# One unrolled front stage for the first attention of a two-layer decoder, with the values kept on chip

### What is the reference?

```python
x = _layernorm(x + _L0_attn_ref(x, ...))    # x: (4, 1024, 256), 16 heads of 16
# ... five more sublayers, which the change does not touch

def _L0_attn_ref(q, W_query, W_key, W_val, W_out):
    norm = 1.0 / np.sqrt(KEY_DIM)
    Q = jnp.einsum('bsd,hdk->hbsk', q, W_query)
    K = jnp.einsum('bsd,hdk->hbsk', q, W_key)
    V = jnp.einsum('bsd,hdv->hbsv', q, W_val)
    scores = norm * jnp.einsum('hbqk,hbnk->hbqn', Q, K)
    attn = jax.nn.softmax(scores, axis=-1)
    heads = jnp.einsum('hbqn,hbnv->hbqv', attn, V)
    return jnp.einsum('hbqv,hve->bqe', heads, W_out)
```

### What was edited?

The functions `load_tokens` and `attention_project` go away; their work stands in `attention`, in unrolled code, with no barrier ahead of the first maxima. X is loaded in 8 chunks, the weights after the first. TensorE turns chunk c+1, projects chunk c and its values, and from chunk 3 on also makes 8 score tiles for maxima per chunk. ScalarE copies the turns and the values; GpSimd makes the low part and writes the ones; VectorE makes the rest and takes the maxima. The values stay in SBUF, 17 columns per head (16 values and a one) in place of 32. The 12 pieces of units 0, 1 and 2 are loaded between the stores of parts. The steps after that change only in where they find the values.

```diff
-def attention(nc, a, q_parts, k_parts, v_rows, outs, room):
+def attention(nc, a, X, XT, ident, q_parts, k_parts, outs, room, spare):
...
+    FIRST = 2 * PER + 1
+    EARLY = NC - LEAD // (2 * PER)
+    ROW = H0 * (HD + 1)
+    FAR = QT + N // ROW
...
-        va = room[:, 0, :].rearrange("p (s k h d) -> p s k h d", s=SLOTS, k=KB, h=HG)
+        flat_spare = spare[:, :, :].rearrange("p u s -> p (u s)")
+        v_far = m.sb("v_far", [P, (NT - FAR) * ROW + HD])
+        regions = ((flat_spare[:, HALF // 2 * S:HALF * S], 0, QT), (room[:, 0, :], QT, FAR), (v_far[:, :], FAR, NT))
...
+        parts = flat_spare[:, 0:DEPTH * 3 * CH // 2].bitcast(BF16).rearrange("p (s l c) -> p s l c", s=DEPTH, l=3)
+        wv = flat_spare[:, DEPTH * 3 * CH // 2:2 * S].rearrange("p (k f) -> p k f", k=DT)
+        rest = spare[:, 2, :].rearrange("p (s c) -> p s c", s=DEPTH)
+        wqk = spare[:, 3, :].rearrange("p (o k f) -> p o k f", o=2, k=DT)
...
+        front = m.ps("front", [P, 4, CH])
+        scores_t, acc = front[:, 0:BANKS, :], front[:, BANKS, :]
+        pp, pv, tp = front[:, 0:DEPTH, :], front[:, DEPTH, :].rearrange("p (t d) -> p t d", t=2), front[:, DEPTH + 1, :]
...
+        def v_of(tile, first=0, size=ROW):
+            region, start = [(r, start) for r, start, end in regions if start <= tile < end][0]
+            return region[:, (tile - start) * ROW + first:(tile - start) * ROW + first + size]
...
+            def send_parts(c, o):
+                b, n = c * CH // S, c * PER + o
+                cols = slice(c * CH % S, c * CH % S + CH)
+                dst = (q_parts, k_parts)[o // DT][:, b * D + (o % DT) * P:b * D + (o % DT + 1) * P, cols]
+                sp.wait_ge(low_ready, n + 1)
+                sp.dma_start(dst.rearrange("l f t -> f l t"), parts[:, n % DEPTH, :, :]).then_inc(parts_kept[n % DEPTH], 16)
+            def wait_kept(chunks):
+                for s in range(DEPTH):
+                    sp.wait_ge(parts_kept[s], chunks * PER // DEPTH * 16)
+            sp.dma_start(ident[:, :], a["ident"]).then_inc(id_landed, 16)
+            for c in range(NC):
+                b, t = c * TPC // QT, c * TPC % QT
+                sp.dma_start(X[:, c * TPC:(c + 1) * TPC, :],
+                             a["x"][b, t * P:(t + TPC) * P, :].rearrange("(t p) d -> p t d", p=P)).then_inc(x_landed[c], 16)
+                if c == 0:
+                    for o, src in enumerate(("wq0", "wk0")):
+                        sp.dma_start(wqk[:, o, :, :], a[src].rearrange("(k p) f -> p k f", p=P)).then_inc(w_landed, 16)
+                    sp.dma_start(wv[:, :, :], a["wv0"].rearrange("(k p) f -> p k f", p=P)).then_inc(w_landed, 16)
+            for c in range(NC):
+                for o in range(PER):
+                    send_parts(c, o)
+                    n = c * PER + o
+                    if n == FIRST:
+                        wait_kept(2)
+                    if FIRST <= n < FIRST + 4:
+                        load(0, range((n - FIRST) * 3, (n - FIRST + 1) * 3))
+                    if FIRST + 4 <= n < FIRST + 16:
+                        for j in range((n - FIRST - 4) * 2, (n - FIRST - 3) * 2):
+                            load(1 + j // 12, [j % 12])
+                    if n == NC * PER - 3:
+                        send_top(0)
+            wait_kept(NC)
...
-            pool.memset(ks[STACK:P, :, :, :], 1.0).then_inc(ones_ready, 1)
+            for n, (region, start, end) in enumerate(regions):
+                size = (end - start) * ROW
+                pool.memset(region[:, 0:size].rearrange("p (h w) -> p h w", w=HD + 1)[:, :, HD], 1.0).then_inc(v_ones, 1)
+                pool.wait_ge(v_ones, 2 * n + 1)
+                pool.memset(region[:, size:size + HD], 1.0).then_inc(v_ones, 1)
+                pool.wait_ge(v_ones, 2 * n + 2)
+            for n in range(NC * PER):
+                pool.wait_ge(mid_ready, n + 1)
+                if n:
+                    pool.wait_ge(low_ready, n)
+                pool.tensor_tensor(parts[:, n % DEPTH, 2, :], rest[:, n % DEPTH, :], parts[:, n % DEPTH, 1, :],
+                                   ALU.subtract).then_inc(low_ready, 1)
+                if n % PER == PER - 1 and n // PER < SLOTS:
+                    pool.wait_ge(low_ready, n + 1)
+                    pool.memset(ks[STACK:P, n // PER, :, :], 1.0).then_inc(ones_ready, 1)
+                    pool.wait_ge(ones_ready, n // PER + 1)
...
-                if t % STEPS == 0:
-                    pe.wait_ge(v_landed[u % SLOTS], (u // SLOTS + 1) * 16)
                 for h in range(HG):
-                    mm = pe.matmul(acc[h * 32:(h + 1) * 32, :], va[:, u % SLOTS, kb, h, :],
+                    mm = pe.matmul(acc[h * 32:(h + 1) * 32, :], v_of(u // NG * KB + kb, (u % NG * HG + h) * (HD + 1), 2 * HD),
                                    probs[:, t % DEPTH, h, :], start=(kb == 0), stop=(kb == KB - 1))
                 mm.then_inc(pv_done, 1)
-            for n in range(LEAD):
-                slot = job_bank()
-                top_half(n, slot, 0)
-                top_half(n, slot, 1)
-            pe.wait_ge(ones_ready, 1)
+            def turn(c, pair):
+                n = c * 2 + pair
+                if pair == 0:
+                    pe.wait_ge(x_landed[c], 16)
+                if n:
+                    pe.wait_ge(turned_out, n)
+                for k in range(DT):
+                    for t in range(2):
+                        col = k * 2 * P + t * P
+                        mm = pe.transpose(tp[:, col:col + P], X[:, 2 * n + t, k * P:(k + 1) * P], ident[:, :])
+                mm.then_inc(turned, 1)
+            def project(c, o):
+                n = c * PER + o
+                if o == 0:
+                    pe.wait_ge(turned_out, (c + 1) * 2)
+                if n >= DEPTH:
+                    pe.wait_ge(rest_ready, n - DEPTH + 1)
+                for kk in range(DT):
+                    mm = pe.matmul(pp[:, n % DEPTH, :], wqk[:, o // DT, kk, (o % DT) * P:(o % DT + 1) * P],
+                                   XT[:, kk, c * CH:(c + 1) * CH], start=(kk == 0), stop=(kk == DT - 1))
+                mm.then_inc(p_ready, 1)
+            def project_values(c, t):
+                if t % 2 == 0 and c + t:
+                    pe.wait_ge(v_copied, c * DEPTH + t // 2)
+                col = c * CH + t * P
+                for kk in range(DT):
+                    mm = pe.matmul(pv[:, t % 2, :], XT[:, kk, col:col + P], wv[:, kk, :], start=(kk == 0), stop=(kk == DT - 1))
+                if t % 2:
+                    mm.then_inc(v_ready, 1)
+            pe.wait_ge(id_landed, 16)
+            turn(0, 0)
+            turn(0, 1)
+            pe.wait_ge(w_landed, 48)
+            for c in range(NC):
+                for o in range(PER):
+                    if o % 2 == 0 and c + 1 < NC:
+                        turn(c + 1, o // 2)
+                    project(c, o)
+                    project_values(c, o)
+                    if c >= EARLY:
+                        for n in range(2):
+                            top = (c - EARLY) * 2 * PER + o * 2 + n
+                            slot = job_bank()
+                            top_half(top, slot, 0)
+                            top_half(top, slot, 1)
+            pe.wait_ge(ones_ready, SLOTS)
+            pe.wait_ge(rest_ready, NC * PER)
+            pe.wait_ge(v_copied, NC * DEPTH)
...
+                if n == 0:
+                    for s in range(DEPTH):
+                        act.wait_ge(parts_kept[s], NC * PER // DEPTH * 16)
...
+            def keep_turn(n):
+                act.wait_ge(turned, n + 1)
+                act.copy(XT[:, :, n * 2 * P:(n + 1) * 2 * P], tp[:, :].rearrange("p (k t) -> p k t", k=DT)).then_inc(turned_out, 1)
+            def high(n):
+                act.wait_ge(p_ready, n + 1)
+                if n >= DEPTH:
+                    act.wait_ge(parts_kept[n % DEPTH], n // DEPTH * 16)
+                act.copy(parts[:, n % DEPTH, 0, :], pp[:, n % DEPTH, :]).then_inc(high_ready, 1)
+            def mid(n):
+                act.wait_ge(rest_ready, n + 1)
+                act.copy(parts[:, n % DEPTH, 1, :], rest[:, n % DEPTH, :]).then_inc(mid_ready, 1)
+            def keep_values(c, s):
+                act.wait_ge(v_ready, c * DEPTH + s + 1)
+                if c + s == 0:
+                    act.wait_ge(v_ones, 6)
+                for t in range(2):
+                    last = act.copy(v_of(c * TPC + s * 2 + t).rearrange("p (h w) -> p h w", w=HD + 1)[:, :, 0:HD],
+                                    pv[:, t, :].rearrange("p (h w) -> p h w", h=H0))
+                last.then_inc(v_copied, 1)
             act.wait_ge(warmed, 1)
             act.activation(warm[:, :], warm[:, :], ACT.Exp)
+            keep_turn(0)
+            keep_turn(1)
+            for c in range(NC):
+                for o in range(PER):
+                    if o % 2 == 0 and c + 1 < NC:
+                        keep_turn((c + 1) * 2 + o // 2)
+                    high(c * PER + o)
```

(99 more changed lines are left out.)

### Where does the old version spend its time?

How to read it: one execution, slowest core, us unless ns; L and a number is a source line. 1 busy time by engine, 2 the same in 40 slices (tenths; PEclk the granted TensorE clock), 3 DMA queues, 4 the chain that set the end, 5 groups by cost and what they waited for, 6 DMA issues and landing times. The chain is left out here.

```text
span 2782.8 us, 54091 instructions
## 1 busy us (share of the span) xinstructions
PE 2541.3 (91%) x22674; PEld 1580.6 (57%) x22674; DVE 1791.5 (64%) x3029; ACT 1338.5 (48%) x2182; POOL 305.3 (11%) x158
## 2 busy tenths in 40 slices
PE   6859999999999898999999999997989888889886
PEld 3402222222222374555558999995544686878785
DVE  3568888888887184332338999993697444545455
ACT  3306777777777664111115666664232243434343
POOL 0010000000000014000000000000203434232420
PEclk9959999999999999999999999998999799999998
DMA  3784242424220110000000000001002323232320
GB/s 122 223 121 55 38 58 36 62 32 62 32 32 2 30 46 31 1 1 0 1 1 1 1 1 1 1 1 35 0 1 96 106 71 97 75 99 73 102 78 18
DMA packets 118383, 127.94 MB, mean 46 GB/s; under 512 B 19715, under 2 KB 101254, under 8 KB 115590
## 3 DMA queue, kind: packets, MB, share of 16 engines
q1 hardware_dynamic: 118150, 124.57, 19.7%
HBM read 90.58 MB, written 33.55 MB: 45 GB/s over the span
## 5 line engine op out<-in xcount | busy, mean ns | idle before, releaser
L440 DVE TENSOR_REDUCE top<-scores 128x1 f32<-128x1024 f32 x512 | 602.7, 1218 | 124.4 <-PE scores L357 124.3
L423 ACT ACTIVATE XT<-scores_t 128x512 f32<-128x512 f32 x1024 | 552.9, 599 | 215.7 <-PE scores_t L368 202.9
L357 PE MATMUL scores<-ks,qs 96*128 96x512 bf16 x1024 | 362.7, 400 | 36.9 <-DMA ks<-k_parts 25.2
L368 PE MATMUL scores_t<-qs,ks 99*128 99x512 bf16 x1024 | 348.4, 384 | 7.5 <-ACT XT L423 4.6
L368 PEld LDWEIGHTS scores_t<-qs,ks 99*128 99x128 bf16 x1024 | 97.7, 97 | 324.2 <-ACT XT L423 237.5
L379 PE MATMUL acc<-XT 128*32 128x512 f32 x2048 | 273.6, 606 | 0.7 <-ACT XT L423 0.7
L948 DVE SCALAR_TENSOR_TENSOR early<-pu,bu,sg 128x512 f32<-128x512 f32 x64 | 48.1, 751 | 263.6 <-PE pu L875 263.6
L1063 ACT ACTIVATE early<-early,shift 128x1024 f32<-128x1024 f32 x128 | 147.1, 1149 | 142.4 <-DVE early L1077 142.0
L1166 PE MATMUL pgt<-ident,spare 128*128 128x128 f32 x1536 | 186.5, 279 | 6.7 <-DVE spare L1095 5.0
L931 ACT ACTIVATE sg<-pg,bg 128x512 f32<-128x512 f32 x64 | 44.0, 687 | 308.9 <-PE pg L875 308.9
L357 PEld LDWEIGHTS scores<-ks,qs 96*128 96x128 bf16 x1024 | 98.0, 99 | 160.1 <-DVE top L440 53.3
(11 more groups left out here) (313 smaller groups left out, 3837.3 us busy)
## 6 DMA issues: line engine op xcount, KB each, us to landing
qs<-q_parts SPq DMA_DIRECT2D x96, 128.0 KB, 6.9
ks<-k_parts SPq DMA_DIRECT2D x96, 128.0 KB, 7.5
v_rows<-v_out SPq DMA_DIRECT2D x32, 256.0 KB, 3.2
XT<-v_rows SPq DMA_DIRECT2D x16, 512.0 KB, 11.5
expert_slot<-in_b_up SPq DMA_DIRECT2D x4, 2048.0 KB, 7.8
expert_slot<-in_a_up SPq DMA_DIRECT2D x4, 2048.0 KB, 10.3
hot_d<-kept_xt SPq DMA_DIRECT2D x128, 64.0 KB, 2.0
expert_slot<-in_route_down SPq DMA_DIRECT2D x4, 2048.0 KB, 11.0
```

The costliest lines, as they stand in the source:

```text
L357: mm = pe.matmul(scores[:, slot, half * CH:(half + 1) * CH], qs[0:STACK, u % SLOTS, h, q * P:(q + 1) * P], ks[0:STACK, u % SLOTS, h, half ...
L368: pe.matmul(scores_t[:, n % BANKS, :], ks[0:ROWS, u % SLOTS, h, kb * P:(kb + 1) * P], qs[0:ROWS, u % SLOTS, h, qh * CH:(qh + 1) * CH], sta ...
L423: act.activation(probs[:, t % DEPTH, h, :], scores_t[:, n % BANKS, :], ACT.Exp, scale=float(HD) ** -0.5).then_inc(p_ready, 1)
L440: dve.tensor_reduce(top[:, n % TOPS:n % TOPS + 1], scores[:, slot, :], AX.X, ALU.max).then_inc(job_read, 1)
```

### What were the times without the change?

| what | before |
|---|---|
| time, median of 3 | 2788.57 us |
| time of the profiled execution | 2784.64 us |
| span of its profile | 2782.8 us |
| TensorE busy, share of the span | 2541.3 us, 91% |
| VectorE, ScalarE, GpSimd busy | 1791.5, 1338.5, 305.3 us |
| mean granted TensorE clock | 0.959 of full |
| granted clock at 150 to 175 and 175 to 200 us | 0.50 and 0.50 |
| TensorE busy in 300 to 400 us | 98.94 of 100 us |
| load of X, issue to landing | 4096 KB, 14.8 us |
| stores of parts, issue to landing | 384 KB each, 3.0 us (q) and 2.6 us (k) |

### Faster or slower?

The kernel now needs 2.7% less time.

The kernel after the change takes 2712.88 us (median of 4 runs, 2711.37 to 2714.97) against 2788.61 us before (2788.52 to 2789.05): ratio 0.9728, 95% interval 0.9714 to 0.9741, 75.7 us faster. The forecast was 2733 us with a range down to 2714.

What follows compares the result with a forecast made beforehand. PE's work was taken to bound the stretch before the steps: 130 us, plus 12 us start and 18 us stalls, put the first scores_t product at about 160 us, 55 us earlier; 2788.6 - 55 = 2733 us, range 2714 to 2756.

Steps and rivals of the forecast that it cites:

- only the stretch ahead of the steps changes: Before the attention's regular steps: only this changes; the first scores_t product starts 55 us earlier and later stages move with it.
- the maxima would hide beside the projections: Front stretch: maxima run beside projections of chunks 3 to 7; DVE's about 70 us hides behind PE's 130 us.
- priced the products for the maxima at full clock: PE, 80 half products of the maxima: 0.47 us each at low clock, by estimate half at full clock, 20 us.
- PE's work, put at 130 us: PE ahead of the steps: projections 63.1, values 28.9, turns 17.4 and half products of the maxima 20 us.
- the forecast start of the steps, 160 us: First scores_t product: starts at about 160 us, 55 us earlier than the 215.22 us of before.
- the wait for the first unit's keys, 25.2 us, off the path: PE ahead of the maxima: 25.16 us wait for ks leaves the path, as three units load while later chunks are projected.
- the start and the stalls at 12 + 18 us: Front stretch: some 12 us for the first eighth of X and the weights, plus 18 us for stalls.
- The rival of the prediction: Two parts buffers' loop sets the pace: 14 us per pair of blocks, 224 us for 16, kernel about 2800; slower 0.03.
- the prediction's bound was 3.8 us: POOL's low part in the rival's loop: 3.8 us, its price for twice that size.
- the prediction took 8: Stores of parts in the rival's loop: a store behind queued loads takes some 8 us.
- the 25 us of waiting for keys: Maxima in the kernel before: clock at 0.50 after PE's idle time, 25.16 us of waiting for ks from DRAM.

### Why the direction was right and the time was outside the range

**The cause of the gain.** Work that the old kernel did one after the other ahead of the attention's steps now runs side by side, so that the first product of the steps (the first transposed scores) starts at 138.4 instead of 215.2 us. That is 76.8 us, against 75.7 us in the measured times. With the 40 maxima taken behind the projections that start moved later by 26.4 us (kernel 2735.1 us), and by a further 12.8 us with the loads of queries and keys for the first three units (a unit is a batch with four heads) behind the projections too (2748.7 us).

The latter kernel has projections, wait and maxima one behind the other like the old one, and its trace accounts for the other 37.6 us: its projections start 33.5 us earlier (10.0 against 43.5 us), take 1.4 us less, and the wait for keys behind them is 2.7 us shorter. The 33.5 us ahead of the projections are three things in the two traces. The first turn (the transposition of two tiles of tokens) started at 16.7 us, when all of X had landed, and starts at 5.4 us with an eighth of it. All sixteen turns stood there and took 20.6 us; now three do, which take 4.6 us. And PE waited 6.15 us for the weights, which were loaded only behind the turns. Undone alone, the first gave back 11.7 us (PE waits for all of X, 2722.7 us) and the second 21.8 us (all turns first, 2731.5 us, where a turn took 1.8 us in place of the old 1.30). The wait for the weights was not put back alone.

**What the prediction had right.** It said that only the stretch ahead of the steps changes and that the rest moves with it: the stretch from the first to the last of those products is 729.4 us before and 728.5 after. It said that the maxima would hide beside the projections. DVE is busy for 48.30 of 50 us when they stand alone, and for 54.71 of 65 us, with PE busy for 64.41, in the stretch that has both. It also priced the products for the maxima at full clock: the granted clock is 1.00 from 70 to 135 us.

**The step that failed: PE's work, put at 130 us, is 107 us.** The prediction added up the busy times of the groups of before (63.1 for projections, 28.9 for values, 17.4 for turns) and 20 us for the 80 half products of the maxima (128 queries by 512 keys each). The busy time of a group counts each burst of its instructions from the first start to the last end, though the next group's first instruction has already begun on PE, and the turns of the old kernel stood alone. In the trace after, from start to start, a block's projection takes 1.72 us, a tile's values 0.86, a turn of two tiles 0.44 and four half products 0.86. That makes 55.0 + 27.5 + 7.0 + 17.2 = 106.8 us. The turns were furthest off, 7.0 for 17.4 us: one that stands alone lasts 1.1 us from the first start to the last end, with nothing behind it to overlap that. The term was 23 us too large, and the forecast start of the steps, 160 us, was 21.6 us too late.

The Trainium skill, page TensorE: Matmul & The Clock Gate, Part 2, says that the drain of one product overlaps the filling of the next, so that back to back only the columns count. By its figure of 215.7 ns for 512 columns a group of four would take 0.86 us, an estimate, and the trace agrees for the bf16 half products, which have 512 columns: four take 105.82 - 104.96 = 0.86 us. For the f32 products of the values, which have 256 columns and stand in the trace as two instructions each, an instruction takes the same 0.215 us (108.84 - 107.98 for four), so there the columns alone don't give the time.

**A second step missed, and luck covered it.** The prediction took the wait for the first unit's keys, 25.2 us, off the path; 12.6 us of it stayed. It put the start and the stalls at 12 + 18 us, two terms that were judged, as no row gives them, and they came to 31.6 us (138.4 - 106.8). That the sizes agree is luck, as the parts are others. PE first works at 5.8 us, and waits 12.6 us for those keys and 4.0 us for the rows of maxima. The other 9 us or so are the first turns (4.6 us for three that would cost 1.3 between projections), the slow pace behind the wait (6.1 us from 61.97 to 68.09 us for work that takes 3.4 at full clock), and short waits. The loop through the two buffers in which the parts wait for their stores, for which most of the 18 us was meant, barely reaches PE: ScalarE waits 13.5 us for stores, but PE only 0.9 us for VectorE's rest of a block.

**The rival of the prediction**, with that loop setting the pace and 2800 us, did not come about. The third bf16 part of a block takes 1.16 us on POOL, where the prediction's bound was 3.8 us, and the median store lands 2.9 to 3.0 us after its issue, where the prediction took 8 without a row for it.

**Was it the values that stay on chip, or work that changed its engine?** Only in small part. With the values' old traffic put back as dead weight the first product of the steps moved by 8.4 us and the kernel took 2717.3 us, so that most of the 76.8 us does not hang on it. The projections by themselves took 97.8 us before and 96.4 us in the new code with loads and maxima behind them, and the 96.4 us hold 13 turns of some 5.7 us in all. So the new code makes the projections about 7 us faster, by estimate; which of the moves between engines gives these was not isolated.

**Where the load of keys stands.** With the maxima late, loading the units between the stores saves 12.8 us, not the 22.4 us of the wait it removes, as the projections get slower by 8.5 us and the maxima take 50.0 us in place of 48.8. In the kernel as changed, a wait of 12.6 us is left ahead of the first maxima. Issuing the first unit's 12 pieces in one go took it to 10.4 us, and the first product of the steps came 2.9 us sooner. There 9.7 of the 10.4 us lie behind the last issue, so that most of the wait is the pieces' way through the queue and not the time of their issue.

### What carries over to other kernels?

Before you add up what TensorE has to do in a merged stage, take the time from start to start of products in a stretch where it never waits, not the mean or the busy time of a group: here the two differed by 23 of 130 us. Stages in a row that have different limits (here TensorE for projections, VectorE for maxima, DMA for loads, the wait for ScalarE's copy for turns) can be worth merging even when each looks busy; what the merge brought here was each stage's time alone less what its instructions cost TensorE in a full stretch, as with the maxima, 50 us alone and 17 us beside the projections. And what a load saves when it is moved beside other transfers is its wait less what it does to them: here 12.8 of 22.4 us.

### What did the runs show of the hardware that was not expected?

The low clock during the maxima does not need a long idle stretch ahead. The prediction had put it down to the 25 us of waiting for keys. With the maxima directly behind the projections (the last values start at 113.99 us, the first half product at 114.85), the granted clock is 1.00 up to 120 us, 0.59 from 120 to 125 and 0.50 from 125 to 150 us. Before it fell, PE worked at the pace of VectorE's maxima: it waited for it once for 2.53 us and then about 0.5 us ahead of each pair of half products, and was busy for 1.94 of the 5 us from 115 to 120. From 125 to 150 us it is busy for 21.90 of 25 us, at 0.50. The clock costs little there, since VectorE is busy for all 25.00 us and so sets the pace.

After a wait of 12.6 us PE begins at half the pace: the first projection behind it takes 3.62 us for what takes 1.88 us at full clock, with a granted clock of 0.59 from 55 to 70 us.
